# Returning the routed experts' rows by scatters beside later experts, with the shared expert moved behind them

**Trace summary.** How to read it: one execution, slowest core, us unless ns; L and a number is a source line. 1 busy time by engine, 2 the same in 40 slices (tenths; PEclk the granted TensorE clock), 3 DMA queues, 4 the chain that set the end, 5 groups by cost and what they waited for, 6 DMA issues and landing times.

```text
span 763.7 us, 13614 instructions
## 1 busy us (share of the span) xinstructions
PE 673.5 (88%) x4911; PEld 483.1 (63%) x4911; DVE 472.9 (62%) x941; ACT 340.1 (45%) x696; POOL 403.6 (53%) x387
## 2 busy tenths in 40 slices
PE   2659999999999999999999998899990657899996
PEld 1537676777666676767677665499990445565554
DVE  4746777777798767887677985433432364345444
ACT  1236666656575746666656663323320112222221
POOL 6438777776867779787879765540007750000000
PEclk9569999999999999999999999999995677799999
DMA  9530000000000000000000001557723100011110
GB/s 278 143 110 1 2 1 1 1 2 1 1 2 2 5 8 8 8 5 2 7 6 4 6 2 54 168 148 219 200 55 87 45 24 1 0 32 32 31 31 27
DMA packets 55767, 33.61 MB, mean 44 GB/s; under 512 B 13825, under 2 KB 54264, under 8 KB 55578
## 3 DMA queue, kind: packets, MB, share of 16 engines
q1 hardware_dynamic: 51722, 28.53, 13.3%
q0 software_dynamic: 2048, 3.28, 1.5%
q10 hardware_dynamic: 1936, 0.99, 0.5%
HBM read 25.83 MB, written 7.86 MB: 44 GB/s over the span
## 4 chain that ended last, share of the span: by engine, by line
PE 72%; DVE 11%; POOL 8%; issue 4%; DMA 2%; ACT 1%; SPq 1%; POOLq 0%; ACTq 0%; DVEq 0%
PE PS L737 10%; PE PS L724 10%; PE PS L659 6%; PE PS L672 6%; PE PS L1044 4%; PE PS L693 4%; PE PS L682 4%; PE PS L941 4%; PE PS L1031 4%; PE PS L1034 4%; POOL oT L589 3%; PE PS L718 3%; PE PS L951 3%; PE PS L746 2%; PE PS L782 2%
## 5 line engine op out<-in xcount | busy, mean ns | idle before, releaser
L1440 DVE TENSOR_REDUCE part_max<-PS 128x2 f32<-128x768 f32 x128 | 122.3, 956 | 54.4 <-PE PS L693 53.8
L489 POOL TENSOR_TENSOR p_sum<-p_sum,pT_all 128x512 f32<-128x512 f32 x94 | 119.7, 1274 | 41.6 <-ACT pT_all L1199 38.2
L475 POOL TENSOR_TENSOR rk<-ssm,neg_half 128x8 f32<-128x8 f32 x64 | 110.3, 1724 | 5.3
L1199 ACT ACTIVATE pT_all<-PS,mask_bias 128x512 f32<-128x512 f32 x128 | 85.2, 691 | 57.8 <-PE PS L724 57.8
L724 PE MATMUL PS<-qT,kT 64*128 64x256 f32 x768 | 99.5, 379 | 0.0
L737 PE MATMUL PS<-pT_all,v_cur 128*64 128x256 f32 x768 | 93.5, 383 | 0.0
L724 PEld LDWEIGHTS PS<-qT,kT 64*128 64x128 f32 x768 | 74.3, 190 | 9.5
L589 POOL DMA_INDIRECT oT<-slots_out,dest_out x32 | 33.1, 1033 | 76.5 <-DMA slots_out<-actT 67.4
L659 PE MATMUL PS<-w_qkv,actT 128*128 128x128 f32 x512 | 69.1, 280 | 1.8 <-DVE actT L1413 1.8
L1432 DVE TENSOR_TENSOR kn<-PS,rk 128x512 f32<-128x512 f32 x64 | 43.9, 686 | 34.4 <-POOL rk L475 34.3
L659 PEld LDWEIGHTS PS<-w_qkv,actT 128*128 128x128 f32 x512 | 63.8, 196 | 2.2 <-issue 2.2
(11 more groups left out here) (233 smaller groups left out, 1190.7 us busy)
## 6 DMA issues: line engine op xcount, KB each, us to landing
slots_in<-zero_row SPq DMA_DIRECT2D x1, 2560.0 KB, 10.8
w_qkv<-slots_in SPq DMA_DIRECT2D x32, 80.0 KB, 2.2
slots_out<-actT SPq DMA_DIRECT2D x32, 80.0 KB, 2.0
w_g<-in_L_ffn_wg SPq DMA_DIRECT2D x16, 128.0 KB, 2.4
w_u<-in_L_ffn_wu SPq DMA_DIRECT2D x16, 128.0 KB, 2.5
oT<-in_L_ffn_wg SPq DMA_DIRECT2D x16, 128.0 KB, 2.5
oT<-in_L_ffn_wu SPq DMA_DIRECT2D x16, 128.0 KB, 2.5
ctxT<-in_L_ffn_wd SPq DMA_DIRECT2D x16, 128.0 KB, 2.8
```

The costliest lines, as they stand in the source:

```text
L475: g.tensor_tensor(rk[:, part], ssm[:, part], neg_half[:, 0:8], ALU.pow).then_inc(rk_done, 1)
L489: g.tensor_tensor(p_sum[n % 2][:, :, :], first[:, :, :], pT[c][:, :, :], ALU.add) \
L1199: s_.activation(pT[c][:, :, :], src, ACT.Exp, bias=mask_bias[:, tile_c:tile_c + 1]) \
L1440: v_.tensor_reduce(part_max[:, i // 2, i % 2, :], PS[:, M_BANK:M_BANK + 2, 0:NKEY // 2], AX.X, ALU.max) \
```

**Old kernel.**

| what | value |
|---|---|
| time, median of 3 runs | 769.93 us (769.73 to 770.9) |
| profiled execution: its own time, and the span of its trace | 765.82 us, 763.7 us |
| busy share of the span: PE, PEld, DVE, ACT, POOL | 88%, 63%, 62%, 45%, 53% |
| granted TensorE clock, whole span | 0.941 of full |
| 515 to 560 us (experts): PE busy, clock | 14.86 to 15.00 of each 15 us, 1.00 |
| one expert's matmuls in the chain of waits | 1.13 us (L941) and 0.87 us (L951), next expert 2.14 us later |
| 575 to 590 us: PE busy, clock, POOL busy | 0.00 of 15 us, 0.50, 11.60 us |
| 605 to 620 us: PE busy, clock, POOL busy | 9.95 of 15 us, 0.73, 11.90 us |
| 650 to 665, 665 to 680 us: PE busy, clock | 11.83 of 15 us, 0.70; 14.66 of 15 us, 0.95 |
| attention output of the second batch added (L1774), in the chain | at 624.84 us |

**Computes.**

```
shared = silu(xf @ sg) * (xf @ su) @ sd             # xf: 1024 tokens x 128, hidden 256
... 4 of 32 experts are chosen for each token, with gates by softmax
pos  = place of the choice among the earlier choices of the same expert
keep = pos < capacity                               # capacity 160 at 1024 tokens
buf[e, p] = xf[tok]                                 # 32 x 160 rows, kept choices alone
h     = silu(buf @ wg) * (buf @ wu)                 # 128 -> 256
out_e = h @ wd                                      # 256 -> 128
routed[tok] += out_e[e, pos] * gate * keep
result = shared + routed
```

**Modification.** The 160 slots of an expert are split: 128 of them form a head tile, and the 32 left over form a quarter of a tile that four experts share. Each slot row becomes 136 wide: behind the token's 128 values it carries the numbers of its four experts and the numbers of the four rows in `y_rows` (1024 tokens x 4 choices) to which results may go. For each group of four experts DVE picks the matching row number of each slot, and GpSimd scatters the result tiles straight to `y_rows`, one scatter for each expert's head and one for the shared quarter tile: 40 scatters in all, issued as the results leave PSUM. Empty slots are out of bounds and dropped; `y_rows` is cleared at the start of the kernel. The gathers are replaced by four plain loads of 512 KB. The shared expert is computed behind the routed ones, and the experts' loops are written out.

```
+
+    HEAD = P
+    TAIL = CAP - HEAD
+    GRP = P // TAIL
+    NGRP = NE // GRP
+    W = D + 2 * K0
+    NROW = NB * S * K0
...
-        slots_in = nc.dram_tensor("slots_in", (NE * CAP, D), f32, kind="Internal").ap()
-        slots_out = nc.dram_tensor("slots_out", (NE * CAP, D), f32, kind="Internal").ap()
+        slots_in = nc.dram_tensor("slots_in", (NE * CAP, W), f32, kind="Internal").ap()
+        y_rows = nc.dram_tensor("y_rows", (NROW, D), f32, kind="Internal").ap()
...
+        h_rows = sb("h_rows", [P, XT, W])
+        h_tok = h_rows[:, :, 0:D]
+        top_f = h_rows[:, :, D:D + K0]
+        NONE = 2.0 * NROW
...
+        xe = [spare1[:, 1920 + i * W:1920 + (i + 1) * W] for i in range(XRING)]
+        xeT = [spare1[:, i * GRP * CAP:(i + 1) * GRP * CAP].rearrange("d (e c) -> d e c", e=GRP) for i in range(2)]
+        sge = [spare1[:, (2 * GRP + HT * i) * CAP:(2 * GRP + HT * (i + 1)) * CAP].rearrange("p (j c) -> p j c", j=HT)
+               for i in range(2)]
+        xt = [spare2[:, i * W:(i + 1) * W] for i in range(2)]
+
+        ye = [spare2[:, 2 * W + i * (GRP + 1) * D:2 * W + (i + 1) * (GRP + 1) * D]
+              .rearrange("p (e d) -> p e d", e=GRP + 1) for i in range(3)]
+        heT = ([buf[:, :, :].rearrange("p t d -> p (t d)")[:, i * HT * CAP:(i + 1) * HT * CAP]
+                for buf in (kq_sq, kn) for i in range(3)]
+               + [kT[0][:, i * HT * CAP:(i + 1) * HT * CAP] for i in range(2)])
+        heT = [h.rearrange("p (j c) -> p j c", j=HT) for h in heT]
...
             sp.dma_start(slots_in.rearrange("(p a) d -> p a d", p=P),
-                         zero_row[:, :].unsqueeze(1).broadcast_to([P, NE * CAP // P, D])) \
+                         zero_row[:, :].unsqueeze(1).broadcast_to([P, NE * CAP // P, W])) \
+                .then_inc(slots_cleared, 16)
+            sp.dma_start(y_rows.rearrange("(p a) d -> p a d", p=P),
+                         zero_row[:, 0:D].unsqueeze(1).broadcast_to([P, NROW // P, D])) \
                 .then_inc(slots_cleared, 16)
...
+            def load_head(e):
+                sp.dma_start(xe[e % XRING], slots_in[e * HEAD:(e + 1) * HEAD, :]).then_inc(x_slot[e % XRING], 16)
+
+            def load_tails(g):
+                sp.dma_start(xt[g % 2], slots_in[NE * HEAD + g * P:NE * HEAD + (g + 1) * P, :]) \
+                    .then_inc(xt_slot[g % 2], 16)
...
-            for r in range(4):
-                load_pair(r, r)
+            load_head(0)
+            load_tails(0)
+            for e in range(1, XRING):
+                load_head(e)
+                if e == GRP:
+                    load_tails(1)
+            for e in range(NE):
+                sp.wait_ge(y_filled, e + 1)
+                if e + RING < NE:
+                    load_weights(e + RING, e % RING)
+                if e + XRING < NE:
+                    load_head(e + XRING)
+                if e % GRP == GRP - 1:
+
+                    if e + RING < NE:
+                        for i in range(e - GRP + 1, e + 1):
+                            load_down(i + RING, i % RING)
+                    if e // GRP + 2 < NGRP:
+                        load_tails(e // GRP + 2)
+                if e == RING + GRP + 3:
+                    for i in range(4):
+                        load_pair(i, i)
+            for i in range(3):
+                sp.wait_ge(y_stored[i], 16 * (GRP + 1) * len(range(i, NGRP, 3)))
+            for b in range(NB):
+                sp.dma_start(yg[:, QT * b:QT * (b + 1), :, :].rearrange("p t k d -> p t (k d)"),
+                             y_rows.rearrange("(t p k) d -> p t (k d)", p=P, k=K0)[:, QT * b:QT * (b + 1), :]) \
+                    .then_inc(gathered[b], 16)
...
-            g.memset(zero_row[:, :], 0.0).then_inc(consts_ready, 1)
+            g.memset(zero_row[:, 0:D], 0.0)
+            g.memset(zero_row[:, D:W], -1.0).then_inc(consts_ready, 1)
 
             g.memset(ones_f[:, :], 1.0).then_inc(consts_ready, 1)
+            link(g.iota(h_rows[:, :, D + K0:W], pattern=[[P * K0, XT], [1, K0]], base=-int(NONE),
+                        channel_multiplier=K0, allow_small_or_imprecise_dtypes=True))
+            for i in range(GRP):
+                link(g.iota(tail_e[i * TAIL:(i + 1) * TAIL, :], pattern=[[GRP, NGRP]], base=i, channel_multiplier=0,
+                            allow_small_or_imprecise_dtypes=True))
             pool.wait_ge(ld_hidden, 16)
...
             def scatter(b, i):
 
                 t, k = QT * b + i // K0, i % K0
-                pool.wait_ge(dest_ready, 2 * (b + 1))
+                pool.wait_ge(dest_ready, b + 1)
                 g.indirect_dma_start(
                     out=slots_in[:, :],
                     out_offset=bass.IndirectOffsetOnAxis(ap=dest_in[:, t, k:k + 1], axis=0),
-                    in_=h_tok[:, t, :], in_offset=None,
+                    in_=h_rows[:, t, :], in_offset=None,
                     bounds_check=NE * CAP - 1, oob_is_err=False).then_inc(scattered, 16)
...
-            for r in range(4):
-                pool.wait_ge(y_stored[r], 16 * NE // 4)
-            def gather(t):
-                for k in range(K0):
-                    g.indirect_dma_start(
-                        out=yg[:, t, k, :], out_offset=None, in_=slots_out[:, :],
-                        in_offset=bass.IndirectOffsetOnAxis(ap=dest_out[:, t, k:k + 1], axis=0),
-                        bounds_check=NE * CAP - 1, oob_is_err=False).then_inc(gathered[t], 16)
-
-
+
+            def return_rows(g_, i):
+                g.indirect_dma_start(
+                    out=y_rows[:, :],
+                    out_offset=bass.IndirectOffsetOnAxis(ap=dest_y[g_ % 3][:, i:i + 1], axis=0),
+                    in_=ye[g_ % 3][:, i, :], in_offset=None,
+                    bounds_check=NROW - 1, oob_is_err=False).then_inc(y_stored[g_ % 3], 16)
+
+            for e in range(NE):
+                if e % GRP == 0:
+                    pool.wait_ge(ids_ready, e // GRP + 1)
+                pool.wait_ge(y_evac, e + 1)
+                return_rows(e // GRP, e % GRP)
+                if e % GRP == GRP - 1:
+                    return_rows(e // GRP, GRP)
 
             for r in range(NB + 3):
...
-                if r < NB:
-                    gather(QT * r + 1)
...
             count_back(NB - 1)
-            shared_up(0)
-            shared_up(1)
             kv1(6)
             kv1(7)
-            shared_up(2)
-            shared_up(3)
+            pe.wait_ge(kv1_kept, 8)
+
+            def turn_rows(e):
+
+                if e % GRP == 0:
+                    pe.wait_ge(xt_slot[e // GRP % 2], 16 * (e // GRP // 2 + 1))
+                pe.wait_ge(x_slot[e % XRING], 16 * (e // XRING + 1))
+                if e >= 2:
+                    pe.wait_ge(xeT_done, e - 1)
+                if e % GRP == 0:
+                    t.transpose(PS[:, e % 2, P:2 * P], xt[e // GRP % 2][:, 0:D], ident[:, :])
+                t.transpose(PS[:, e % 2, 0:P], xe[e % XRING][:, 0:D], ident[:, :]).then_inc(t_filled, 1)
+
+            def widen(e):
+                pe.wait_ge(xeT_done, e + 1)
+                pe.wait_ge(w_slot[e % RING], 48 * (e // RING + 1))
+                if e >= 2:
+                    pe.wait_ge(he_done, e - 1)
+                for a, w in enumerate((w_g[e % RING], w_u[e % RING])):
+                    for j in range(HT):
+                        last = t.matmul(PS[:, 2 + 2 * a + e % 2, j * CAP:(j + 1) * CAP],
+                                        w[:, j * P:(j + 1) * P], xeT[e // GRP % 2][:, e % GRP, :],
+                                        start=True, stop=True)
+                last.then_inc(gu_filled, 1)
+
+            def narrow(e):
+                pe.wait_ge(he_done, e + 1)
+                if e >= 2:
+                    pe.wait_ge(y_evac, e - 1)
+                for j in range(HT):
+                    last = t.matmul(PS[:, 6 + e % 2, 0:D], heT[e % 8][:, j, 0:HEAD], w_d[e % RING][:, j, :],
+                                    start=(j == 0), stop=(j == HT - 1))
+                if e % GRP == GRP - 1:
+
+                    for j in range(HT):
+                        for i in range(GRP):
+                            ei = e - GRP + 1 + i
+                            last = t.matmul(PS[i * TAIL:(i + 1) * TAIL, 6 + e % 2, D:2 * D],
+                                            heT[ei % 8][:, j, HEAD:CAP], w_d[ei % RING][:, j, :],
+                                            start=(j == 0), stop=(j == HT - 1), skip_group_check=True,
+                                            tile_position=(0, i * TAIL))
+                last.then_inc(y_filled, 1)
+
+            for e in range(NE + 2):
+                if e < NE:
+                    turn_rows(e)
+                if 0 <= e - 1 < NE:
+                    widen(e - 1)
+                if e >= 2:
+                    narrow(e - 2)
+
+
+            pe.wait_ge(y_evac, NE - 1)
+            for v in range(4):
+                shared_up(v)
             pe.wait_ge(sh_mul, 4)
...
             keep_kv1(5)
```

(174 more changed lines are left out.)

**Outcome.** New time over old: 0.9858, so faster.

The new kernel takes 759.3 us (median of 4 runs, 755.32 to 761.2) against 769.83 us before: a ratio of 0.9858, 95% interval 0.9833 to 0.9883. The profiled execution took 755.32 us, the fastest of the four; its span is 753.5 us, the granted clock 0.948.

The account below looks back on a forecast made before the run. The prediction took GpSimd's 32 gathers to bind the stretch between experts and second attention. Its terms, 15.5 - 4.4 + 0.5, gave about 12 us off the old kernel's 769.83 us: 758 us, range 749 to 766.

Parts of the forecast that it names:

- The scatters hide beside the experts, and only two remain at the end: Expert stage: five scatters per four experts, 6.5 us, hide under 8.6 us of matmuls; two remain, about 2.6 us.
- The shared expert fills about 13 us behind the experts, and the sum begins after it: After the routed experts: TensorE fills the wait for rows with the shared expert; DVE is free near 584.5 us.
- The 3 us put down for the first plain load of rows: After the last scatter lands: the first plain load takes 3 us, so rows are there near 581 us.
- The second batch's attention output 15.5 us earlier: Second attention: without gathers the second batch's output, at 624.8 us before, comes near 609; 15.5 us won.
- 4.4 us for the start of the experts: Experts' start: a charge of 4 us for the first experts and 0.4 us for the longer address.
- plus 0.5: Term of the sum, +0.5 us of gain, beside experts keeping their columns at 0 to -1 us.
- 4 us for a cold start of the experts: Before the experts: TensorE idles from about 487 us, the profile's clock falls to 0.50; 4 us charged.
- 0.4 us for the longer address: A charge of 0.4 us for the longer address, added to the 4 us for the first experts.
- Experts keep their columns: 0 to -1 us: Routed experts' matmuls: the columns stay the same, so their time changes by 0 to -1 us.
- The strongest way to slower: Experts: seven small DVE operations per four experts and lumped quarter products add 0.5 us each; 16 us more, 774 us; slower 0.06.

**Why the prediction was right, and where its sum was wrong.**

The forecast was 758 us (749 to 766) and faster; measured were 759.3 us. The main cause of the gain is the one it named: the gathers on GpSimd paced the second attention. With them alone exchanged for plain loads (of rows in order, not matched to the tokens), the old kernel took 751.0 us in place of 769.2, and in the new kernel the way from the first sum to the fourth batch's attention output takes 38.5 us in place of 57.7.

- *The scatters hide beside the experts, and only two remain at the end:* right. Each took 0.97 us and 0.3 us to the next, 6.4 us for a group of four experts, and with the quarter tiles loaded in time a group takes 7.4 us of matmuls. TensorE waits for DVE only 2.2 us in the whole stage.
- *The shared expert fills about 13 us behind the experts, and the sum begins after it:* right, 576.57 to 589.64. With it put back in front the kernel took 758.0 us, no difference: the sum then began 8.1 us behind the last results in place of 12.6, but in its trace two spells of lower clock made the experts slower, 80.8 us in place of 76.9. The 3 us put down for the first plain load of rows were read from no row; these loads took 3.6 to 3.8 us where the sum waited for them.
- *The second batch's attention output 15.5 us earlier, less 4.4 us for the start of the experts and plus 0.5:* about 12 us were forecast in all, and it stood at 615.4 against 624.8, 9.4 us earlier. The rounds were right (25.8 us from the first sum to this output; 24.5 had been assumed). What was late was the experts' end: they took 76.9 us in place of 70.6.
- *4 us for a cold start of the experts, since TensorE idles ahead of them from 487 and the clock falls, and 0.4 us for the longer address:* about right in size, but not for this reason alone. The first down product came 7.0 us after the first transposition, 3.2 us before the change. The granted clock was 0.50 from 485 to 504 us, but it had fallen before the idle time: TensorE was busy until 491, and at the lower level, so that the idle time began 4 us later than forecast. DVE also spent 6.6 us on the row numbers of the first group while GpSimd ran three selects of 2.2 us. With the selects moved behind the second attention (759.4 us in one run), DVE's operations took 0.22 us each in place of 1.1 (mean of four) and 2.15, and the first down product came after 5.8 us: the selects were 1.2 of the 3.8 us, and the first two experts' products at the lower clock remain for the rest.
- *"Experts keep their columns: 0 to -1 us" is the step that failed,* by two errors that nearly cancel. The first: the quarter products of four experts run at the same time in four column groups: 0.57 us for a group, 1.74 us at the old price of 0.22 us each. A group without waits takes 7.4 us in place of 8.56, some 9 us over the stage. In the kernel with the quarter tiles loaded early, giving each expert its quarter product by itself raised the time from 745.9 to 761.0 us, by more than these 9 us, which the lines explain only in part. The Trainium skill, TensorEngine Tiling (Array Packing), section Overview, gives up to 4 times for a dimension of 32 or less; the trace agrees: 0.57 us for four experts, 0.55 us for one alone.
- *Against that stands a wait that the sum did not hold:* the load of a group's quarter tile came late in SyncE's queue, four times behind the loads of an expert's gate and up weights and of four experts' down weights (four of 0.47 us each), and TensorE stood still for 2.5 to 2.8 us each time; a fifth time, without weights ahead, for 0.3 us; 10.7 us in all. With this load three experts earlier and ahead of the down weights the kernel took 745.9 us: the change as made had given back more than half of what it could win.
- *The strongest way to slower, DVE's seven small operations stretching every expert by 0.5 us,* did not happen: after the first group they take about 1.15 us for four experts and fit between the products.

So the forecast came out within 2 us partly by luck: a saving of some 9 us and a wait of 10.7 us were both missed. The way of the gain was understood, the experts' own time was not.

**What to carry to other kernels.**

When results are sent back beside later work, look at what paced the consumer: here 32 indirect gathers of 1.3 us each held a loop that needs 38 us without them. When a load is shared by several steps, count the queue ahead of it: here a load of 68 KB came too late by 2.5 to 2.8 us each time that weights were loaded ahead of it, 10.7 us in all with the one time that it was not, and moving it ahead of four of them and three steps up gave back 13 us (9.8 between the traces). Products with few columns of weights are worth collecting until four can run side by side.

**What the runs showed of the hardware.**

- Sixteen fp32 instructions with 32 columns of weights, in four column groups, took 0.57 us, in pairs of the same group 0.60 us; four of one expert alone took 0.55 us. Which neighbour stands where hardly counted (746.4 us in one run against 745.9).
- DVE operations on 128x4 numbers, both operands in SBUF, took 2.15 us beside a GpSimd select of 2.2 us and 0.22 us without it. The Trainium skill, SBUF — State Buffer, section Who interferes with whom, says that a DVE instruction with two SBUF inputs contends with a GpSimd instruction that reads SBUF; the trace agrees, with DVE held for the length of the select.
- GpSimd's scatters of 128 rows took 0.97 us each, all 40 within 969 to 987 ns, while DVE was busy for about 5 to 8 of each 15 us.
- With the shared expert in front, the clock fell to the lower of its two levels in two of TensorE's waits for a quarter tile, of 3.7 and 2.6 us: 2.13 us in place of 1.09 for the same products, mean 0.77 from 515 to 530 us. In the new kernel, with waits of 2.5 to 2.8 us, it stayed at 1.00 through the experts' later part, from 515 us on.
